# The second attention of a two-block transformer written anew: mixing folded into the query weights, norms from Gram forms, split products, weights split ahead

**Profile.** How to read it: one execution, slowest core, us unless ns; L and a number is a source line. 1 busy time by engine, 2 the same in 40 slices (tenths; PEclk the granted TensorE clock), 3 DMA queues, 4 the chain that set the end, 5 groups by cost and what they waited for, 6 DMA issues and landing times. The chain is left out here.

```text
span 3034.2 us, 47566 instructions
## 1 busy us (share of the span) xinstructions
PE 2734.2 (90%) x13056; PEld 2178.9 (72%) x13056; DVE 1782.3 (59%) x2679; ACT 1506.4 (50%) x3107; POOL 737.0 (24%) x607
## 2 busy tenths in 40 slices
PE   3799978989897999889999789989899898899998
PEld 2688757777775888568777568768677685677776
DVE  7345457777684455555555547657566575645554
ACT  2444357667674444333333366666656664333333
POOL 3500023122223200003343231221312211033433
PEclk6899989999998999889999989999999998999999
DMA  5345411011011355257777421110211110477777
GB/s 169 116 162 187 142 43 37 28 33 35 26 38 45 111 192 192 93 151 241 246 241 242 132 59 33 48 44 29 60 32 38 55 28 18 138 238 239 241 241 227
DMA packets 206755, 354.39 MB, mean 117 GB/s; under 512 B 23080, under 2 KB 52264, under 8 KB 206376
## 3 DMA queue, kind: packets, MB, share of 16 engines
q1 hardware_dynamic: 203144, 345.17, 36.4%
q10 hardware_dynamic: 3552, 8.49, 0.8%
HBM read 294.33 MB, written 59.24 MB: 117 GB/s over the span
## 5 line engine op out<-in xcount | busy, mean ns | idle before, releaser
L765 POOL TENSOR_TENSOR acted_f<-acted_f,w_all_f 128x512 f32<-128x512 f32 x222 | 288.2, 1298 | 603.5 <-ACT acted_f L842 589.3
L1711 ACT ACTIVATE probs_a<-probs_a,minus_peak_a 128x256 f32<-128x256 f32 (+1 forms) x512 | 239.2, 470 | 31.9 <-DVE minus_peak_a L1859 31.9
L1439 POOL TENSOR_TENSOR wi_low_a<-w_in_a,wi_high_a 128x256 fp32r<-128x256 f32 (+1 forms) x98 | 98.7, 1008 | 529.7 <-ACT wi_high_a L1680 529.7
L636 DVE TENSOR_TENSOR prod_f<-acted_f,banks 128x512 f32<-128x512 f32 x128 | 88.0, 687 | 235.7 <-ACT acted_f L603 235.7
L1439 POOL TENSOR_TENSOR wo_low_a<-w_out_a,wo_high_a 128x256 fp32r<-128x256 f32 x128 | 120.7, 943 | 351.5 <-ACT wo_high_a L1685 351.5
L881 DVE TENSOR_TENSOR h_tail_f<-prod_f,h_tail_f 48x512 fp32r<-48x512 f32 x111 | 142.7, 1286 | 85.9 <-ACT h_tail_f L850 85.9
L848 ACT ACTIVATE h_high_f<-prod_f 128x512 fp32r<-128x512 f32 x111 | 70.1, 632 | 241.6 <-DVE prod_f L871 235.5
L1870 DVE TENSOR_TENSOR probs_a<-probs_a,inverse_a 128x512 f32<-128x512 f32 (+1 forms) x256 | 180.8, 747 | 4.4
L786 PE MATMUL banks<-xn_low_f,gu_f 128*128 128x512 f32 (+1 forms) x444 | 174.6, 393 | 0.0
L785 PE MATMUL banks<-xn_high_f,gu_f 128*128 128x512 f32 (+1 forms) x444 | 174.5, 393 | 0.0
L787 PE MATMUL banks<-xn_high_f,gu_f 128*128 128x512 f32 (+1 forms) x444 | 173.4, 390 | 0.0
(11 more groups left out here) (328 smaller groups left out, 8024.3 us busy)
## 6 DMA issues: line engine op xcount, KB each, us to landing
gu_f<-expert_split SPq DMA_DIRECT2D x333, 256.0 KB, 3.0
dn_f<-expert_split SPq DMA_DIRECT2D x222, 256.0 KB, 3.6
expert_split<-ex_split_f SPq DMA_DIRECT2D x96, 512.0 KB, 3.0
w_all_f<-combine_rows SPq DMA_DIRECT2D x111, 256.0 KB, 3.8
ex_raw_f<-in_ffn_raw SPq DMA_DIRECT2D x96, 256.0 KB, 3.4
w_out_a<-in_attn_o SPq DMA_DIRECT2D x128, 128.0 KB, 2.1
w_qk_a<-in_attn_qk SPq DMA_DIRECT2D x64, 256.0 KB, 2.6
gu_sh_f<-expert_split SPq DMA_DIRECT2D x48, 256.0 KB, 2.9
```

Of the source, the lines that this page charges most:

```text
L765: nc.gpsimd.tensor_tensor(acted[i][z].unsqueeze(1), acted[i][z].unsqueeze(1), w_all[z, bass.ds(n & 1, 1)], ALU.mult).then_inc(weighted[i], 1)
L1439: nc.gpsimd.tensor_tensor(low, raw, high.bitcast(F32), ALU.subtract).then_inc(done, 1)
L1711: last = nc.scalar.activation(row, row, ACT.Exp, bias=minus_peak[b][:, i, s:s + 1], accum_out=total[b][:, i, s:s + 1])
```

**Starting point.**

| what | value |
| --- | --- |
| device time, median of 3 runs | 3037.88 us (3036.33 to 3052.17) |
| the profiled execution | 3036.03 us, span 3034.2 us |
| mean granted TensorE clock | 0.952 |
| TensorE matmul busy | 2734.2 us (90%) |
| VectorE busy | 1782.3 us (59%) |
| ScalarE busy | 1506.4 us (50%) |
| GpSimd busy | 737.0 us (24%) |
| mean DMA rate | 117 GB/s |

**Task.**

```python
x = x + 0.5 * ffn0(layernorm(x)); x = x + attn0(layernorm(x)); x = x + 0.5 * ffn0(layernorm(x))
x = x + 0.5 * ffn1(layernorm(x)); x = x + attn1(layernorm(x)); x = x + 0.5 * ffn1(layernorm(x))

# attn1: H, D = 16, 128, hidden width 256, B, L = 8, 256; SEQ_SHIFTS has 16 entries, CHANNEL_SHIFTS = [1, 2, 4, 8]
q = _rmsnorm(x @ wq.T + bq, gq).reshape(B, L, H, D)      # the norm is over all 2048 columns
k = _rmsnorm(x @ wk.T + bk, gk).reshape(B, L, H, D)
v = (x @ wv.T + bv).reshape(B, L, H, D)
idx = (np.arange(L)[None, :] - shifts[:, None]) % L
k_sh, v_sh = k[:, idx], v[:, idx]                        # 16 keys for each query
q_all = jnp.stack([q] + [jnp.roll(q, c, axis=-1) for c in CHANNEL_SHIFTS], axis=0)
scores = jnp.einsum('cblhd,bslhd->blhsc', q_all, k_sh) * scale
mixed = jnp.einsum('blhsc,c->blhs', scores, w_mix[0])
attn = jax.nn.softmax(mixed, axis=-1)
out = jnp.einsum('blhs,bslhd->blhd', attn, v_sh).reshape(B, L, H * D)
return out @ wo.T + bo
```

**Change tried.**

- The mixing matrix, both gains and the head's query and key weights are combined once per head in the first stage (fold_head): the query weights become the gain-scaled mixing matrix times W_q, stored as `folded`, with small vectors for the biases. There too the Gram forms W_q^T W_q and W_k^T W_k are added up over the heads (`squares`).
- attn1 is a new function, near_attention. A pass over the four chunks computes all norms: form times activations, times activations again, summed over channels. Then one pass of heads for each chunk has queries, keys, values, scores, transposes, context and output projection in one pipeline; the query norm goes into the scale of the exponential, the key norm into the keys. Scores and context are split products. The normalising of the probabilities moves to GpSimd.
- The weights of attn1 (folded queries, keys, values, outputs) are split beside the expert weights in the ffn0 stages, where splitting starts at step 4 of chunk 0: 60 steps in each of the two runs instead of 48. In attn1 they are loaded already split.

```diff
+SPLIT_FROM = 4
+SPLIT_STEPS = 2 * (NCH * T0 - SPLIT_FROM)
+M_AT, K_AT, V_AT, O_AT = 170, 186, 202, 218
...
+                def fold_head(h):
+                    g, j, bank = h // PER, h % PER, m_bank[h % 2]
+                    pe.wait_ge(head_in[g % 2], 16 * (g // 2 + 1))
+                    pe.wait_ge(circ_ready, h + 1)
+                    if h >= 2:
+                        pe.wait_ge(head_taken, h - 1)
+                    for side in range(2):
+                        for kt in range(KT):
+                            w = head_w[:, g % 2, j, side, kt * P:(kt + 1) * P]
+                            nc.tensor.matmul(form_bank[side][:, kt * HID:(kt + 1) * HID], w, head_w[:, g % 2, j, side],
+                                             start=h == 0 and kt == 0, stop=h == HEADS - 1 and kt == KT - 1)
+                            if side == 0:
+                                at = kt * (P + 1)
+                                nc.tensor.matmul(bank[:, at:at + P + 1], w, circ_g[h % 2][:], start=True, stop=True)
+                            else:
+                                nc.tensor.matmul(bank[:, 2 * P + 2 + kt:2 * P + 3 + kt], w, vec[:, 1, h:h + 1],
+                                                 start=True, stop=True)
+                    nc.tensor.matmul(bank[:, 2 * P + 4:2 * P + 5], circ_g[h % 2][:, 0:P], vec[:, 0, h:h + 1],
+                                     start=True, stop=True).then_inc(head_done, 1)
...
@@ -177,6 +222,10 @@
                     spread_rstd(c)
                     if c + 2 < NCH:
                         sum_mean(c + 2)
+                    for h in range(3 * c, 3 * c + 3):
+                        fold_head(h)
+                for h in range(3 * NCH, HEADS):
+                    fold_head(h)
...
+                def take_head(h):
+                    act.wait_ge(head_done, h + 1)
+                    if h >= 4 and h % 2 == 0:
+                        act.wait_ge(m_stored[h // 2 % 2], 16 * (h // 4))
+                    bank = m_bank[h % 2][:]
+                    nc.scalar.activation(m_out[:, h // 2 % 2, h % 2].rearrange("p (k z) -> p k z", k=KT),
+                                         bank[:, 0:2 * P + 2].rearrange("p (k z) -> p k z", k=KT)[:, :, 0:P], ACT.Copy)
+                    nc.scalar.activation(small_out[:, h, 0:2], bank[:, P:2 * P + 2:P + 1], ACT.Copy)
+                    nc.scalar.activation(small_out[:, h, 2:5], bank[:, 2 * P + 2:2 * P + 5], ACT.Copy).then_inc(head_taken, 1)
+                    if h % 2:
+                        act.wait_ge(head_taken, h + 1)
+                        act.dma_start(folded[h // 2], m_out[:, h // 2 % 2]).then_inc(m_stored[h // 2 % 2], 16)
...
+                def make_circ_g(h):
+                    if h >= 2:
+                        dve.wait_ge(head_done, h - 1)
+                    nc.vector.tensor_copy(circ_g[h % 2][:, P:P + 1], vec[:, 0, h:h + 1])
+                    nc.vector.scalar_tensor_tensor(out=circ_g[h % 2][:, 0:P], in0=circ[:], scalar=vec[:, 3, h:h + 1],
+                                                   in1=gk_rows[:, h * D:(h + 1) * D], op0=ALU.mult, op1=ALU.mult
+                                                   ).then_inc(circ_ready, 1)
...
+                ahead = SPLIT_FROM + 3
+                for t in range(ahead):
+                    load_weights(t)
+                expert_load(0)
+                expert_load(1)
+                for t in range(ahead, T0):
+                    load_weights(t)
+                    pass_on(t - ahead)
+                for s in range(T0 - ahead, per_run):
+                    pass_on(s)
...
+                    if t >= SPLIT_FROM:
+                        expert_high(0, t)
                     h_high_part(0, t)
-                with act.Fori(1, NCH) as c:
+                with act.Fori(0, NCH - 1) as c:
                     for t in range(T0):
-                        activate(c, t)
-                        expert_high(c, t)
-                        h_high_part(c, t)
...
+def near_attention(nc, k, tag, a, pieces, squares, smalls):
...
+                @block.tensor
+                    pe.wait_ge(forms_split, 1)
+                    for c in range(NCH):
+                        pe.wait_ge(xc_ready, c + 1)
+                        for side in range(2):
+                            if c:
+                                pe.wait_ge(prod_done, 2 * (c - 1) + side + 1)
+                            for o in range(KT):
+                                out = k.bank[2 * side + o][:]
+                                for kt in range(KT):
+                                    w = slice(o * P, (o + 1) * P)
+                                    hi, lo = form_high[:, side, kt, w], form_low[:, side, kt, w]
+                                    nc.tensor.matmul(out, hi, xc_high[:, kt], start=kt == 0, stop=False)
+                                    nc.tensor.matmul(out, hi, xc_low[:, kt], start=False, stop=False)
+                                    last = nc.tensor.matmul(out, lo, xc_high[:, kt], start=False, stop=kt == KT - 1)
+                            last.then_inc(form_done, 1)
+                        if c:
+                            pe.wait_ge(root_done, c)
+                        for side in range(2):
+                            pe.wait_ge(prod_done, 2 * c + side + 1)
+                            for t in range(TILES):
+                                for kt in range(KT):
+                                    at = side * TILES + t
+                                    last = nc.tensor.matmul(k.bank[4][:, at:at + 1], prods[:, side, kt, t * P:(t + 1) * P],
+                                                            k.mean_mat[:, 0:1], start=kt == 0, stop=kt == KT - 1)
+                        last.then_inc(sums_done, 1)
+                        pe.wait_ge(diag_done, c + 1)
+                        if c:
+                            pe.wait_ge(inv_k_done, c)
+                        nc.tensor.matmul(k.bank[5][:], k.mean_mat[:], diag[:].rearrange("p t q -> p (t q)"),
+                                         start=True, stop=True).then_inc(spread_done, 1)
...
+                    for c in range(NCH):
+                        for side in range(2):
+                            dve.wait_ge(form_done, 2 * c + side + 1)
+                            if c:
+                                dve.wait_ge(sums_done, c)
+                            for o in range(KT):
+                                last = nc.vector.scalar_tensor_tensor(
+                                    out=prods[:, side, o], in0=k.bank[2 * side + o][:], scalar=lin2[:, 2 * side + o:2 * side + o + 1],
+                                    in1=k.xn[:, o, chunk(c)], op0=ALU.add, op1=ALU.mult)
+                            last.then_inc(prod_done, 1)
+                        dve.wait_ge(root_done, c + 1)
+                        if c:
+                            dve.wait_ge(spread_done, c)
+                        nc.vector.reciprocal(inv[:], root[:]).then_inc(inv_step, 1)
+                        dve.wait_ge(inv_step, 2 * c + 1)
+                        nc.vector.tensor_scalar(q_scale[:, c], inv[:, 0].rearrange("p (s i) -> p i s", s=2), D ** -0.5, None,
+                                                ALU.mult).then_inc(inv_step, 1)
+                        nc.vector.tensor_tensor(diag[:], k.ident[:].unsqueeze(1).to_broadcast([P, TILES, P]),
+                                                inv[:, 1].unsqueeze(2).to_broadcast([P, TILES, P]), ALU.mult
+                                                ).then_inc(diag_done, 1)
...
+            @block.gpsimd
...
+                def normalise(c, h, b):
+                    pool.wait_ge(inverted, n(c, h))
+                    for i in range(2):
+                        last = nc.gpsimd.tensor_tensor(probs[b][:, :, i], probs[b][:, :, i],
+                                                       inverse[b][:, i].unsqueeze(2).to_broadcast([P, 2, SEQ]), ALU.mult)
+                    last.then_inc(normed, 1)
...
+            @block.tensor
+                def product(out, w, w_low, z, z_low, start=True, stop=True):
+
+                    nc.tensor.matmul(out, w, z, start=start, stop=False)
+                    nc.tensor.matmul(out, w, z_low, start=False, stop=False)
+                    return nc.tensor.matmul(out, w_low, z, start=False, stop=stop)
+
+                def queries(c, h):
+                    pe.wait_ge(q_in, 16 * n(c, h))
+                    pe.wait_ge(k_scaled, n(c, h))
+                    for kt in range(KT):
+                        w = slice(kt * P, (kt + 1) * P)
+                        last = product(qk_bank[:], wq[:, 0, w], wq[:, 1, w], xc_high[:, kt], xc_low[:, kt], kt == 0, kt == KT - 1)
+                    last.then_inc(q_done, 1)
+
+                def keys(c, h):
+                    pe.wait_ge(k_in, 16 * n(c, h))
+                    pe.wait_ge(q_ready, n(c, h) + 1)
+                    for kt in range(KT):
+                        w = slice(kt * P, (kt + 1) * P)
```

(195 more changed lines are left out.)

340 lines of the change are left out of this document (315 added, 25 removed).

**Estimate beforehand.** TensorE was taken to bind the second attention: 570 + 62 + 80 + 60 = 772 us, no gain on 770. Kernel sum 3038 + 2 + 15 + 2 = 3057 us; forecast 3055 us, range 2965 to 3120.

**Outcome.** New time over old: 1.0702, so slower.

| what | before | after |
| --- | --- | --- |
| device time, median | 3045.03 us (4 runs, 3036.33 to 3055.66) | 3259.05 us (4 runs, 3251.59 to 3267.35) |
| ratio after to before | | 1.0702, 95% interval 1.0649 to 1.0755 |
| span of the profiled execution | 3034.2 us | 3262.9 us |
| mean granted TensorE clock | 0.952 | 0.931 |

A forecast was written before the change was run, and what follows sets the result against it.

The forecast's parts named there:

- +19 us on 3038 us: Whole kernel: 3038 + 2 + 15 + 2 = 3057 us, adding second attention, first stage and FFN splitting; slower 0.48.
- The split products and the folded mixing save 2 us a turn, 125 us in all, and leave 570 us in the loop: Second attention, 64 turns: eight products save 8 x 0.13 us, folded mixing 1.0 us; TensorE left with about 570 us.
- 709.73 - 125 - 22: Second attention: TensorE busy 709.73 us, less 125 us for products and mixing, less 22 us for old norm sums and spreads.
- The norm pass takes 62 us: Second attention, ahead of the head loop: about 13 us per chunk; with constants and pipeline restart 62 us.
- Waits in the steady loop cost 80 us, because the maxima stand before the low part: Second attention's head loop: VectorE about 15 us against TensorE's 18 us per two heads, fixed order; 2.5 us a pair, 80 us.
- Filling and draining four chunks cost 60 us: Second attention: filling and draining of four chunks at 15 us each, 60 us.
- The first stage gets 15 us longer: First stage: sixteen folded heads at some 4 us each, three between each chunk's norm steps, TensorE idling much; adds about 15 us.
- The extra splitting in ffn0 costs 2 us: FFN: the extra splitting of weights adds about 2 us.
- 770 us for the second attention before: Second attention before the change: about 770 us long, TensorE binding with 709.73 us busy.
- The strongest way to the other side: Second attention: VectorE stays ahead, loop waits fall to 60 us, attention ends in 692 us, kernel about 2975 us; faster 0.38.

**Why the forecast had the right side and a size far too small.**

The forecast said 3055 us (2965 to 3120), slower with a chance of 0.48. The size was wrong: the kernel takes 3259.05 us against 3045.03 us, 1.0702 times as long. The side was right but barely forecast, as a sum of +19 us on 3038 us (0.6%), and owes something to luck. **The main cause is the new head loop of the second attention, in which TensorE waits for the low part of the turned probabilities, which VectorE makes too late, and works part of its time at half clock.** VectorE does the mask and the maxima of the next head first. The wait is 117.1 us in 61 of 64 turns (a turn is one head with 512 tokens). The stage went from 801.5 to 919.0 us: 60 us less matmul work at full rate, 127 us more idle time, 51 us more for half clock. (Work at full rate is busy time less half of what was busy at 1.2 GHz, an estimate.) With the context product of that loop alone put back to a plain fp32 matmul, the kernel took 3160.97 us and the stage 827.6 us. With the normalising back on VectorE too, the stage took 791.1 us. Two more causes lie outside of it: 53 us in the two ffn0 stages and 50 us in the first stage.

Step by step, as the forecast put it:

- *The split products and the folded mixing save 2 us a turn, 125 us in all, and leave 570 us in the loop.* Right in kind, too large. The forecast divided the group's busy time by its number of records (0.47 us a plain product of 256 columns). The start-to-start spacing of the records is 0.216 us, two to a product, so 0.43 us; the three split passes take 0.35 us. That makes 8 x 0.08 us and 0.86 us for the mixing, 1.5 us a turn, 95 us in all. The forecast's own terms also give 709.73 - 125 - 22 = 563 us and not 570. The loop's work at full rate was 618 us: 48 us of the miss. Some 16 us of these are traced to no cause, as 718.5 us of work before, less 22 and 95, would leave 601 or 602. The Trainium skill, "FP8 and Floating Point Precision", TensorE Precision Notes, gives true FP32 four passes through the array. By that rule 4 x 256 columns at 2.4 GHz would be 0.43 us, an estimate; the trace agrees.
- *The norm pass takes 62 us.* It took 71.8 us (1853.3 to 1925.1 us) at a mean granted clock of 0.69: 10 us of the miss.
- *Waits in the steady loop cost 80 us, because the maxima stand before the low part.* The mechanism was named rightly and mis-sized, and one term was left out. From the first transposes of a chunk to those of its fourteenth head 153.8 us passed with 120 us of work at full rate, so four chunks lost 135 us: 106 us of waiting where the forecast had 80, and 29 us for the granted clock, which fell to 1.2 GHz for 58 us of the 615 us and which the forecast did not count. With the waits filled by 72 us of discarded matmuls, the clock stayed up in this part and the stage got 27 us shorter: 34 us of clock came back in all. With the low part moved ahead of the maxima the stage was 60 us shorter, 36 us of idle time and 33 us of clock, less 9 us that show as work.
- *Filling and draining four chunks cost 60 us.* They cost 94 us: 232 us lie outside the steady parts, with 138 us of work at full rate, 70 us of idle time and 24 us for half clock. At each end only one head is in flight, and TensorE waits for hand-overs. Only the trace shows this; no run took it away. With plain context and normalising on VectorE it stayed: 55 of the 182 us of a chunk lay outside the steady part.
- *The first stage gets 15 us longer.* It got 49.6 us longer. Without the folding it took 101.0 us. The forecast had the amount about right, 16 heads at 4 us against 54 us more of TensorE busy time (30.3 to 84.6). What failed is the overlap: most of it was to vanish in TensorE's idle time. Against the stage without folding, 40 us shorter, there are 46 us more of work at full rate and 9 us more for half clock, and only 14 us less idle time. With all folding behind the norms it took 133.6 us, and in five kernels with the folding between the steps 135.3 to 141.4 us, so its place accounts for 2 to 8 us of the 50. How the idle time that is left divides between hand-overs of small results and loads was not tried apart.
- *The extra splitting in ffn0 costs 2 us.* It cost 53 us in the two runs, and this step failed in its reasoning: it priced VectorE's and ScalarE's added work, which did fit, and did not look at the queue. The load of the next ffn0 weights stood behind a store that waits until VectorE has split a piece (47.7 us in nine waits of the queue), so ScalarE waited 45.8 us for weights in chunk 0. Starting that waiting one load later gave back all of it (267.1 and 270.5 us).

The steps missed by 48 + 10 + 55 + 34 + 35 + 51 = 233 us. The forecast also took 770 us for the second attention before, where the stretch measured like the 919.0 us is 801.5 us, which takes 32 us off again. With the forecast's own 19 us and 11.5 us of the first attention this gives about 232 us; the two profiled executions differ by 229 us. The strongest way to the other side, VectorE staying ahead with 60 us of waits in the loop, did not come about. The kernel with plain context and normalising on VectorE comes near it in the steady part: 127 us from first to fourteenth head with 124 us of work.

GpSimd's normalising was no visible cost in the changed kernel (7.1 us of waits ahead of the transposes) because another wait hid it. Once the low part was out of the way it was the longest, 53.7 us with the low part ahead of the maxima and 48.8 us with the plain context. With the plain context, normalising on VectorE made the stage 36.5 us shorter. Two groups make that chain long, GpSimd's normalising in the changed kernel and the exponentials of both kernels (before first, then after):

```profile
L2312 POOL TENSOR_TENSOR probs_a<-probs_a,inverse_a 128x512 f32<-128x512 f32 x128 | 130.6, 1042 | 674.6 <-DVE inverse_a L2540 674.6
```

```profile
L1711 ACT ACTIVATE probs_a<-probs_a,minus_peak_a 128x256 f32<-128x256 f32 x253 | 125.2, 497 | 25.1 <-DVE minus_peak_a L1859 25.1
```

```profile
L2459 ACT ACTIVATE probs_a<-probs_a,scaled_peak_a,q_scale_c_a 128x256 f32<-128x256 f32 x256 | 150.7, 590 | 152.5 <-DVE scaled_peak_a L2536 152.5
```

Two normalisings take 2.04 us on GpSimd against 2 x 0.688 = 1.38 us on VectorE, and the four exponentials of a turn take 4 x 0.093 = 0.37 us more since the query norm is a scale operand of each.

**What to carry to other kernels.**

A split product saves TensorE little (here 0.31 us on four products by the spacing of the records) and puts a whole extra operation of VectorE between two products; count the hand-over and where the low part stands in VectorE's order before counting columns. When TensorE waits about 2 us in every turn, price the wait and also the matmuls that may run at half clock, which in the steady part of the loop here were 29 us beside 106 us of waiting. When work is put on a queue that also feeds the main loop, ask which semaphore each issue waits for: here one load issued earlier was worth 53 us.

**What the runs showed of the hardware that was not expected.**

- In the steady part of the head loop TensorE never waited longer than 2.1 us, in nearly each turn of 10 to 15 us, and the granted clock still fell to 1.2 GHz for 58 of 615 us. In the kernels where the low part came earlier, the waits were filled, or the context was plain, it was at 1.2 GHz for less than 1 us of these parts. The whole second attention had 164 us at 1.2 GHz, 45 us of them in the norm pass and 61 us at the beginnings and ends of chunks, against 51 us before the change.
- Matmuls of 256 columns started 0.21 us apart at 1.2 GHz and 0.12 us apart at 2.4 GHz. By this spacing the 134.8 us in which TensorE was busy at half clock cost some 60 us. The Trainium skill, "TensorE: Matmul & The Clock Gate", Terms, puts the penalty at the throttled time times one less the granted share. Applied to the busy part alone, 134.8 x 0.5 = 67.4 us, an estimate; it is this figure that the 51 us above rest on.
- The first attention, whose code is the same in all kernels, took between 540.6 and 553.0 us. Its idle time was 65.8 us in the longest (after) and 66.1 us in the shortest (the low part ahead of the maxima). The difference is time at half clock, 58 us against 28 us; why that differs is open. So 11.5 us of the measured difference of the profiled executions is not an effect of the changed code of that stage.
- An exponential of 256 columns took 590 ns with bias and scale as per-row operands and 497 ns with bias alone. The Trainium skill, "ScalarE: Activation LUTs", What ACT_TABLE_LOAD costs, gives about 93 ns for each such operand; the trace agrees, 590 - 497 = 93 ns.
